# Macaron block on one core: last unit's scores in two bank pairs, reworked feed-forward stages, reordered side tasks

## The edit

- In the last unit the scores alternate between duos 0 and 1, and ScalarE, not VectorE, normalises the first three quarters of x for the second feed-forward. `EARLY` is reordered, with other PSUM banks for logits and choice.
- In both feed-forwards the relu writes all 128 rows of `hidden`, multiplied by a 0/1 column `own_rows`; GpSimd no longer zeroes. ScalarE and VectorE zero `blocks` at the start instead of GpSimd.
- Copies of the choice are split 2 and 2 between ScalarE and VectorE (3 and 1 before). Copies to `dispT` and `interT` walk their elements in another order.
- `PLAN` and `OPENING` place the side tasks elsewhere. The amount of arithmetic in attention is the same.

```diff
 PLAN = [
 
-    [("max 2 0 2, shift 1, max 2 0 1", "max 2 0 0"), ("", ""), ("max 2 2 0", ""), ("max 2 1 0, rowsum", "outproj")],
-
-    [("proj 3 0, proj 3 1, rowsum, split 3 0, split 3 1, out_weights", ""), ("", ""), ("", ""),
-     ("max 2 3 2", "max 3 3 3"), ("max 2 2 2, max 2 1 2", "max 2 2 1"), ("max 2 1 1", "max 2 3 1"),
-     ("max 2 3 0, colmax 2", ""), ("", "shift 2, max 3 0 3, outproj")],
-
-    [("max 3 3 2, rowsum, weights 0", "max 3 0 1"), ("", "max 3 0 0"), ("", "max 3 3 1, max 3 0 2, max 3 2 1"),
-     ("max 3 1 1", "max 3 2 0"), ("max 3 1 2, max 3 1 0", "outproj"), ("", ""), ("", "max 3 2 3"),
-     ("max 3 1 3, max 3 3 0", ""), ("max 3 2 2", "colmax 3"), ("proj 0 0", ""), ("", ""), ("shift 3", "")],
-
-    [("split 0 0, proj 0 1", "split 0 1, rowsum"), ("", ""), ("outproj", "proj 1 0"), ("max 0 0 0", "proj 1 1"),
-     ("split 1 0", ""), ("", "split 1 1"), ("", "max 0 1 0, max 0 3 0"), ("proj 2 0", ""),
-     ("proj 2 1, split 2 0", ""), ("", ""), ("split 2 1", ""), ("", "max 1 0 0, max 1 1 1"), ("max 0 2 0", ""),
-     ("colmax 0, max 1 0 1, max 1 3 0", "max 1 2 1"), ("max 1 1 0", "shift 0, max 1 2 0"), ("max 1 3 1", "colmax 1")],
+    [("max 2 0 0", "shift 1"), ("max 2 0 2", ""), ("max 2 1 0", ""), ("rowsum, max 2 2 0", "max 2 0 1, outproj")],
+
+    [("proj 3 0", "split 3 0, proj 3 1, rowsum"), ("", "split 3 1"), ("", ""), ("max 2 3 2", ""), ("", "max 2 2 2"),
+     ("max 2 1 2, max 2 3 0, max 2 1 1, max 2 2 1", "max 2 3 1"), ("", "colmax 2"),
+     ("max 3 3 3, out_weights", "max 3 0 0, shift 2, max 3 3 1, outproj")],
+
+    [("max 3 3 2, rowsum", "max 3 2 0, weights 0"), ("", "max 3 0 3"), ("max 3 1 1", ""),
+     ("max 3 1 0, max 3 0 1", "max 3 1 3, max 3 1 2"), ("", "outproj"), ("", "max 3 2 1"), ("", "max 3 0 2"),
+     ("max 3 3 0, max 3 2 3", "max 3 2 2"), ("", ""), ("proj 0 0", "colmax 3, shift 3"), ("", ""), ("", "")],
+
+    [("proj 0 1", "split 0 0"), ("", "split 0 1"), ("rowsum, outproj", "proj 1 0"),
+     ("max 0 0 0, proj 1 1", "split 1 0, max 0 1 0"), ("", "split 1 1"), ("", ""), ("max 0 3 0", ""),
+     ("proj 2 0", "max 1 1 1, split 2 0"), ("proj 2 1", ""), ("", ""), ("", ""), ("split 2 1", "max 1 0 0"),
+     ("max 0 2 0", "colmax 0"), ("max 1 1 0, max 1 2 0", "max 1 0 1, max 1 3 0"), ("shift 0, max 1 2 1", ""),
+     ("max 1 3 1", "colmax 1")],
 ]
 
 
-OPENING = ("turn 0, turn 1, proj 0 0, proj 0 1, turn 2, turn 3, proj 1 0, split 0 0, latents 0, split 0 1, "
-           "split 1 0, proj 1 1, latents 1, split 1 1, max 0 0 0, max 1 0 1, max 0 1 0, max 0 2 0, max 0 3 0, "
-           "colmax 0, shift 0, step 0, max 1 1 1, step 1, max 1 3 1, max 1 2 1, step 2, max 1 3 0, max 1 0 0, "
-           "max 1 1 0, step 3, proj 2 0, max 1 2 0, colmax 1, proj 2 1, split 2 0, split 2 1")
+EARLY = {0: [("zero", 0), ("zero", 1)],
+         1: [("ln", 0, 2)],
+         2: [("turn", 0), ("zero", 2), ("turn", 1), ("choose", 0)],
+         3: [("logits", 0)],
+         4: [("zero", 3), ("choose", 1)],
+         5: [("flip", 0)],
+         6: [("logits", 1)],
+         9: [("flip", 1)],
+         11: [("ln", 2, 1)],
+         12: [("turn", 2)],
+         13: [("choose", 2)],
+         14: [("logits", 2), ("flip", 2)]}
+
+
+OPENING = ("turn 0, turn 1, proj 0 0, proj 0 1, split 0 0, proj 1 0, split 0 1, split 1 0, proj 1 1, "
+           "split 1 1, turn 2, turn 3, max 0 0 0, latents 0, max 0 1 0, max 0 2 0, max 0 3 0, latents 1, "
+           "max 1 0 1, colmax 0, max 1 3 0, shift 0, max 1 2 1, max 1 1 1, max 1 0 0, max 1 3 1, step 0, "
+           "max 1 2 0, step 1, step 2, proj 2 0, max 1 1 0, proj 2 1, split 2 0, split 2 1, colmax 1, step 3")
...
     if isinstance(p, int) and p == PAIRS - 1 and at[0] == NC - 1 and at[1] > 2 and at[2] < 0:
-        return 0
+        return at[1] % 2
...
-    return 4 + c if f == 0 else 3
+    return 4 + c if f == 0 else 7 if c < 3 else 3
 
 
 def choice_bank(f, c):
-    return c if f == 0 else 2
+    return c if f == 0 else 4 if c < 3 else 2
...
             sp.wait_ge(duo_free[0], USES[0].total)
+            sp.wait_ge(duo_free[1], same_duo_before(TAIL, PAIRS))
             load_f1()
...
-            for c in range(NC):
-                nc.gpsimd.memset(blocks[:, TPC * c:TPC * c + TPC, :, :].bitcast(F32), 0.0).then_inc(blocks_zeroed, 1)
...
-            def zero_hidden(f):
-
-                for q in range(4):
-                    pool.wait_ge(inner_mm, 4 * f + q + 1)
-                    nc.gpsimd.memset(hidden[:, 4 * q:4 * q + 4, :, :], 0.0).then_inc(hidden_zeroed, 1)
-
...
-                    pe.wait_ge(wprep_out, 14)
 
                 for j in range(NE // 2):
+                    if f == 0 and j == 2:
+                        pe.wait_ge(wprep_out, 14)
...
-                                        pe.wait_ge(duo_free[1], same_duo_before(TAIL, PAIRS))
                                         pe.wait_ge(duo_free[2], USES[2].total)
+                                    else:
+                                        pe.wait_ge(xT_ready, 2 * NC + t[1])
                                     turn_xn(2, t[1])
...
+            pe.wait_ge(logit_sum, NC + 3)
             row_sums(ACCS * PAIRS, 1, 2 * SHIFTS.total, ROWSUMS.total - 1)
+            choice_copied(1, 2)
             dispatch(1, range(2, 4))
 
-            pe.wait_ge(logit_sum, NC + 3)
-            choice_copied(1, 2)
-            task(TAIL, ("outproj",), PAIRS, 0)
+            task(TAIL, ("outproj",), PAIRS, 1)
...
+            def normalize(c):
+
+                act.wait_ge(minus_mean_ready, c + 1)
+                for i in range(TPC * c, TPC * c + TPC):
+                    nc.scalar.activation(xn[:, i, :], x_sb[:, i, :], ACT.Identity, bias=minus_mean[:, i:i + 1],
+                                         scale=rstd[:, i:i + 1]).then_inc(xn_ready, 1)
...
                 act.wait_ge(perm_mm, NC * f + c + 1)
-                act.wait_ge(blocks_zeroed, NC * f + c + 1)
-                for r in range(3):
+                act.wait_ge(blocks_zeroed, NC if f == 0 else NC + c + 1)
...
-                    nc.scalar.copy(dispT[:, :, 4 * i:4 * i + 4].rearrange("p e r -> p r e"),
-                                   psum[:, dispatch_bank(f, i), :].rearrange("p (r e) -> p r e", r=QUADS)
+                    nc.scalar.copy(dispT[:, :, 4 * i:4 * i + 4],
+                                   psum[:, dispatch_bank(f, i), :].rearrange("p (r e) -> p e r", r=QUADS)
...
+            act.wait_ge(pool_const, 6)
+            for c in range(2):
+                nc.scalar.copy(blocks[:, TPC * c:TPC * c + TPC, :, :].rearrange("p t r e -> p (t r e)"),
+                               zero_col[:, :].broadcast_to([P, TPC * QUADS * P])).then_inc(blocks_zeroed, 1)
...
+                    act.wait_ge(own_rows_ready, 1 + NS)
                 for q in range(4):
 
                     act.wait_ge(inner_sum, 4 * f + q + 1)
-                    act.wait_ge(hidden_zeroed, 4 * f + q + 1)
                     for s in range(2):
-                        rows = slice(NF * s, NF * s + NF)
-                        nc.scalar.activation(hidden[rows, 4 * q:4 * q + 4, s, :],
-                                             inner[rows, 8 * q:8 * q + 8, :].rearrange("p (j e) g -> p j (e g)", e=2),
-                                             ACT.Relu).then_inc(inner_act, 1)
-                    if f == 0 and q == 1:
+                        nc.scalar.activation(hidden[:, 4 * q:4 * q + 4, s, :],
+                                             inner[:, 8 * q:8 * q + 8, :].rearrange("p (j e) g -> p j (e g)", e=2),
+                                             ACT.Relu, scale=own_rows[:, s:s + 1]).then_inc(inner_act, 1)
+                    if f == 0 and q == 0:
                         copy_value_weights(1)
-
+                    if f == 0 and q == 3:
                         act.wait_ge(wprep_out, 10)
                         nc.scalar.copy(w_hi[:, :, :], wall[:, :, 0, :]).then_inc(w_hi_ready, 1)
                 for j in range(0, NE // 2, 2):
                     act.wait_ge(interT_mm, 16 * f + j + 1)
-                    nc.scalar.copy(interT[:, :, 8 * j:8 * j + 8].rearrange("p g c -> p c g"),
-                                   psum[:, j % 4, :].rearrange("p (c g) -> p c g", g=G)).then_inc(interT_act, 1)
+                    nc.scalar.copy(interT[:, :, 8 * j:8 * j + 8],
+                                   psum[:, j % 4, :].rearrange("p (c g) -> p g c", g=G)).then_inc(interT_act, 1)
...
+                                    for c in range(t[1], t[1] + t[2]):
+                                        normalize(c)
...
+            nc.vector.memset(own_rows[:, :], 0.0).then_inc(own_rows_ready, 1)
+            dve.wait_ge(own_rows_ready, 1)
+            for quad in range(NS):
+                nc.vector.memset(own_rows[NF * quad:NF * quad + NF, quad:quad + 1], 1.0).then_inc(own_rows_ready, 1)
...
+                if k == 2 and c < 3:
+                    nc.vector.scalar_tensor_tensor(out=minus_mean[:, tiles], in0=meanvar[:, tiles, 0], scalar=-1.0,
```

(80 more changed lines are left out.)

## The program it belongs to

```python
def ffn(x, controller, f1, bias, f2):       # groups of 32 tokens, 32 experts x 4 sets, 32 hidden each
    logits = einsum('bgtd,des->bgtes', grouped, controller) + tie
    perm = (logits == max over the group's tokens)
    dispatched = einsum('bgtd,bgtes->bgesd', grouped, perm)
    inner = relu(einsum('bgesd,desf->bgesf', dispatched, f1) + bias)
    intermediate = einsum('bgesf,esfd->bgesd', inner, f2)
    return einsum('bgesd,bgtes->bgtd', intermediate, perm)
def attn(x, wq, w_kv_down, w_k_up, w_v_up, wo):   # 16 heads of 64, latent of 64, rotary q and k, causal
    probs = softmax(q @ k.T / 8 + causal); return (probs @ v) joined over heads @ wo.T
x = x + 0.5 * ffn(layernorm(x)); x = x + attn(layernorm(x)); x = x + 0.5 * ffn(layernorm(x))
```

## The kernel as it stood

| what | before |
|---|---|
| median time (3 runs) | 1142.11 us (1141.2 to 1146.28) |
| profiled execution, its span | 1150.15 us, 1148.4 us |
| TensorE, VectorE, GpSimd, ScalarE busy | 1010.6, 767.1, 699.3, 582.1 us (88%, 67%, 61%, 51%) |
| granted TensorE clock, mean | 0.936 |
| shares of the chain that ended last | PE 57%, POOL 13%, ACT 12%, DVE 12%, issue 6% |
| first product of the first feed-forward ends; second product starts in the chain | 46.40; 55.59 us |
| bias add of 128x512; relu of 32x512 on ScalarE, on VectorE | 0.69; 0.63, 0.91 us, four, eight and eight times |

### Profiler output for the unedited kernel

How to read it: one execution, slowest core, us unless ns; L and a number is a source line. 1 busy time by engine, 2 the same in 40 slices (tenths; PEclk the granted TensorE clock), 3 DMA queues, 4 the chain that set the end, 5 groups by cost and what they waited for, 6 DMA issues and landing times.

```text
span 1148.4 us, 20644 instructions
## 1 busy us (share of the span) xinstructions
PE 1010.6 (88%) x7614; PEld 607.9 (53%) x7614; DVE 767.1 (67%) x1251; ACT 582.1 (51%) x843; POOL 699.3 (61%) x591
## 2 busy tenths in 40 slices
PE   4686599998999899989998999899999998977768
PEld 2575355555555555455555554555555555543447
DVE  8668667576667676677667756775667576744575
ACT  4755354654465446543654465436543654344444
POOL 3301257595669566866696668656965695656530
PEclk9996699899999899999999989999999998997899
DMA  8020000000000000000000000000000000000301
GB/s 242 2 74 1 0 1 1 1 1 1 1 1 2 1 1 1 2 1 1 1 2 1 1 1 2 1 1 1 1 1 1 1 1 1 1 1 1 126 22 38
DMA packets 11520, 15.62 MB, mean 14 GB/s; under 512 B 2624, under 2 KB 7968, under 8 KB 11168
## 3 DMA queue, kind: packets, MB, share of 16 engines
q1 hardware_dynamic: 11424, 14.29, 4.0%
HBM read 13.24 MB, written 1.05 MB: 12 GB/s over the span
## 4 chain that ended last, share of the span: by engine, by line
PE 57%; POOL 13%; ACT 12%; DVE 12%; issue 6%; DMA 0%; ACTq 0%; DVEq 0%; POOLq 0%
PE psum L895 17%; PE psum L875 16%; POOL rowacc L578 11%; PE psum L811 6%; ACT probs L1154 6%; PE psum L856 4%; ACT psum L1129 4%; PE psum L843 3%; PE psum L730 2%; DVE x_sb L1411 2%; PE psum L794 1%; DVE row_max L1382 1%; PE psum L829 1%; POOL probs L561 1%; PE psum L643 1%
## 5 line engine op out<-in xcount | busy, mean ns | idle before, releaser
L578 POOL TENSOR_TENSOR rowacc<-probs,rowacc 128x1024 f32<-128x1024 f32 (+3 forms) x264 | 521.6, 1976 | 101.9 <-ACT probs L1154 80.5
L1154 ACT ACTIVATE probs<-psum 128x1024 f32<-128x1024 f32 (+1 forms) x320 | 283.0, 897 | 414.2 <-PE psum L895 382.9
L1382 DVE TENSOR_REDUCE row_max<-psum 128x2 f32<-128x1024 f32 (+3 forms) x320 | 328.7, 1061 | 121.3 <-PE psum L817 63.9
L875 PE MATMUL psum<-probs,latent 128*64 128x512 f32 (+3 forms) x1280 | 284.4, 568 | 0.0
L578 POOL TENSOR_TENSOR rowacc<-probs 128x1024 f32<-128x1024 f32 x24 | 57.2, 2383 | 185.0 <-ACT probs L1154 185.0
L1129 ACT COPY psum<-psum 32x512 f32<-32x512 f32 x256 | 141.4, 552 | 27.5 <-PE psum L794 21.8
L875 PEld LDWEIGHTS psum<-probs,latent 128*64 128x64 f32 x1280 | 82.3, 144 | 126.4 <-issue 114.3
L895 PE MATMUL psum<-q_hi,k_odd 64*128 64x512 f32 (+3 forms) x640 | 131.3, 412 | 17.7 <-ACT probs L1154 13.0
L895 PE MATMUL psum<-q_hi,k_even 64*128 64x512 f32 (+3 forms) x640 | 131.7, 413 | 12.9 <-ACT probs L1154 8.2
L895 PE MATMUL psum<-shift_rows,ones 64*128 64x512 f32 (+3 forms) x640 | 121.0, 374 | 0.0
L1411 DVE SCALAR_TENSOR_TENSOR x_sb<-psum,rinv,x_sb 128x128 f32<-128x128 f32 x256 | 72.0, 344 | 46.1 <-PE psum L843 45.0
(11 more groups left out here) (120 smaller groups left out, 1233.3 us busy)
## 6 DMA issues: line engine op xcount, KB each, us to landing
f_sb<-in_L_ffn_f_dram SPq DMA_DIRECT2D x2, 2048.0 KB, 9.5
x_sb<-in_L_attn_x_dram SPq DMA_DIRECT2D x4, 256.0 KB, 3.8
cos_sb<-in_rope_cos_dram SPq DMA_DIRECT2D x4, 256.0 KB, 4.3
sin_sb<-in_rope_sin_dram SPq DMA_DIRECT2D x4, 256.0 KB, 5.8
out_dram<-x_sb SPq DMA_DIRECT2D x4, 256.0 KB, 2.3
interT<-in_L_attn_wq_dram SPq DMA_DIRECT2D x1, 512.0 KB, 4.9
interT<-in_L_attn_wo_dram SPq DMA_DIRECT2D x1, 512.0 KB, 4.7
interT<-in_L_attn_w_k_up_dram SPq DMA_DIRECT2D x1, 256.0 KB, 5.6
```

The source lines that it names most:

```text
L578: nc.gpsimd.tensor_tensor(acc, slot[:, :, q0:512], before, ALU.add).then_inc(acc_done, 1)
L875: last = nc.tensor.matmul(psum[64 * h:64 * h + 64, 6, q0:512], latent[:, i, :], probs[:, (UNIT_START[b] + i) % SLOTS, h, q0:512], start=i ...
L1154: nc.scalar.activation(probs[:, (UNIT_START[b] + i) % SLOTS, :, q0:512], psum[:, 2 * duo:2 * duo + 2, q0:512], ACT.Exp, scale=DH ** -0.5). ...
L1382: nc.vector.reduce_max(row_max[:, :, tt, blk % 2, c:c + 1], psum[:, 2 * turn:2 * turn + 2, 0:n], AX_X).then_inc(duo_free[turn], 1)
```

## A guess before measuring

TensorE was taken to bound the kernel between head and tail, with larger gains where other engines end the waits. Terms 4 + 7 + 7.5 + 2.5 + 1.5 + 5 = 27.5 us took 1142.1 to about 1115 us, range 1101 to 1130.

## On the chip

The edit saved 5.0% of the run time.

The changed kernel takes 1085.54 us (1083.66 to 1088.04, 4 runs) against 1142.6 us: a ratio of 0.9497, 95% interval 0.9466 to 0.9529. That is 57 us less, twice the forecast 27.5 and outside the range of 1101 to 1130 us.

What follows compares the result with a forecast made beforehand.

Steps and rivals of the forecast that it cites:

- all pairs and the opening: Seven reordered pairs and the opening: the new order of side tasks wins 4 us together, a guess.
- at most 6 us per 120: Middle pair: TensorE is busy 113.77 of 120 us, so a new order can win no more than 6 us.
- The way to the other side: Seven pairs: the order costs 4 us each in waits, the clock falls in new gaps; 1149 us, slower 0.03.
- The relu without zeroing: Both feed-forwards: without GpSimd's zeroing the second product starts sooner; 7 us won in the first, 7.5 in the second.
- can start about 2.2 us after the first product: 48.6: First feed-forward: the second product needs only a bias add and two relus, so starts at 48.6 instead of 55.6.
- then runs 15.59 us without a break: Second product: 15.59 us unbroken in the first feed-forward; the same length assumed in the second, ending at 1124.3.
- The start and the dispatch: Start: VectorE no longer held up by GpSimd's zeroing, 2.5 us; dispatch: 2 and 2 split and new copy order, 1.5 us.
- The last unit: Last unit: two duos remove 5.2 us of exponential waits, normalisations on ScalarE take about 2 less; 5 of 7 us counted.

Runs made afterwards that it cites:

- the light additions: The kernel before, with GpSimd's running additions cut to 128 columns per head after the first of each unit: 1120.89 us, ratio 0.9782.

## Review

### Why the prediction was wrong

**The main cause: the new order of side tasks between the steps.** Put into the old kernel alone, it won 45 us (1100.77 against 1147.6 us, ratio 0.9607), of the change's 57. The prediction gave all pairs and the opening 4 us. It had found that TensorE was busy for 113.77 of 120 us in a middle pair, so that at most 6 us per 120 were to be had, and then replaced this bound with a guess. The step that failed is "a guess that may well come out at zero": no row stood behind it, though the list of TensorE's waits had one. Take the seven pairs of heads from GpSimd's addition for step 1 of unit 1 in the first pair to the same addition in the last. They went from 815.2 to 778.9 us, 5.2 us for each pair. TensorE's idle time in them fell from 49.0 to 26.4 us. Its waits for ScalarE's exponentials, which still read the bank pair that it needed next, fell from 35.0 to 9.1 us. The way to the other side, waits or clock that the new order adds, did not come.

**How the order does it, as far as shown.** With only the lists of units 1 and 2 new, the waits for exponentials fell to 12.5 us and the kernel won 14 us. With only the lists of units 3 and 0 new, they stayed at 34.1 us and it won 21 us. The second half takes the row sums of unit 2 two steps later, so that TensorE doesn't arrive before GpSimd is done; that move alone won 14 us (ratio 0.9875). The halves add up to 36 of 45 us; the difference is within the noise of the three measurements. What in the lists of units 1 and 2 removes the waits stays open. They are not thinner: the fullest gap between two steps holds five maxima, where it held three. Nor is it the choice of bank pairs by itself. Giving 13 tasks and steps of the old order other bank pairs cut the waits to 9.2 us just as well and made the kernel 42 us slower, as steps then waited for VectorE's splits; other choices were not tried. GpSimd's load, the obvious rival, is not what made TensorE idle: with its work halved, by leaving out part of its additions, the old order won 25 us, but the idle time in the seven pairs stayed at 45.4 us, and 20.6 us of the gain there were clock.

**The clock was left out, and it paid too.** Busy time of TensorE counts work at the low clock as busy, so the 6 us were not quite a bound: of the 5.2 us per pair, 3.2 were idle time and 1.4 clock. Length times one minus the granted clock fell by 10.0 us in the seven pairs. Over the whole kernel it is 72.2 us on average over 13 executions before and 61.5 over 4 after, and 60.8 (51 to 71) with the new order alone.

**The relu without zeroing: half right, and in part by luck.** Forecast were 7 and 7.5 us in the two feed-forwards; the new relu alone, put into the old kernel, won 8.7 us. The steps that failed are that the second product "can start about 2.2 us after the first product: 48.6", and that it "then runs 15.59 us without a break". The first was reckoned from 46.40 us, where only the first quarter of the first product was done; the product ended at 50.4 us.

- In the first feed-forward the whole change won 1.5 us. The second product now starts 6.45 us after the start of the first, where it was 10.3 before and 3.3 forecast: 3.8 us won. It then takes 17.95 us, not 15.59: after 16 matmuls TensorE stands still for 1.9 us. ScalarE still has two copies of value weights, six relus and one more copy to do before it can empty the banks, and those end at 53.1 us. Behind the pause the granted clock is 0.61 and 0.54 for 4 us, and the last 48 matmuls take 12.30 us. With the new relu alone they took 10.61, behind a pause of 0.3 us at a clock of 1.00, and this feed-forward won 3.9 us.
- In the second feed-forward 7.5 us came as forecast, but from two errors that cancel. The second product starts 5.1 us after the start of the first, where 3.4 were forecast, and it takes 14.03 us without a break, where 15.59 were forecast.

**The start and the dispatch: right in size.** Forecast 2.5 and 1.5 us; the first logits matmul of the chain starts at 14.01 instead of 16.04 us, 2.0 won, and from there to the first product it takes 27.7 instead of 29.3 us, 1.5 won. No run takes the edits of this stretch one by one. VectorE's operation on four columns took 4.82 us while GpSimd zeroed `blocks` (2.32 to 9.37 us) and takes 0.17 us without it. By the Trainium skill, GPSIMD Engine Reference, Specifications, GpSimd shares its SBUF interfaces with VectorE, and they contend where the VectorE instruction is in a 2-port mode or has two SBUF inputs. The trace agrees that the two contend; it doesn't show the mode.

**The last unit: right size, wrong cause.** Forecast 5 us, from two bank pairs and from the normalisation on ScalarE. It got 5.9 us shorter, 60.2 to 54.4. But with the new order alone, one bank pair and VectorE's normalisation kept, it was 53.6 us (one execution each). The order removed a wait of 5.1 us that TensorE had before the first transposes, for VectorE's sums into `x_sb`. The two edits did what they were meant to. The waits for exponentials, 5.6 us with the order alone, are gone. The third quarter's four normalisations, 5.19 us on VectorE beside GpSimd's additions in the kernel before, take 1.65 us on ScalarE. TensorE is idle for 7.5 us, against 9.1 with the order alone. What gave this back is the clock: TensorE is busy for 46.8 us, against 44.5 for as many matmuls with the order alone. The rows are length, busy time of TensorE, its weight loads, VectorE, ScalarE and GpSimd, then the granted clock:

```profile
975.00:980.00 5.00, 4.95 (x46) 4.20 (x47) 1.08 (x7) 4.01 (x9) 3.04 (x2) 0.94 0.00 0
980.00:985.00 5.00, 1.51 (x8) 0.96 (x6) 3.75 (x9) 4.58 (x8) 1.31 (x1) 0.50 0.00 0
985.00:990.00 5.00, 5.00 (x18) 1.92 (x16) 0.00 (x0) 2.13 (x3) 2.56 (x2) 0.53 0.00 0
```

The clock falls at 979.4 us, while TensorE is still busy behind its row sums and output product. Then TensorE stands still for 3.5 us, until ScalarE is through with eight normalisations, a table load of 1.28 us, an exponential and a copy. The clock stays low until 989.7 us, 10 us in all. With the order alone it falls at the same place, behind the row sums, TensorE pauses for 0.4 us, and the low clock ends after 3.4 us. The last unit as a whole ran at a granted clock of 0.84 after, and of 0.94 with the new order alone (0.83 before). That the pause kept the clock low is not shown by a run of its own; two bank pairs without ScalarE's normalisation were not tried.

**The tail.** The 8.9 us behind the last unit hold the 7.5 of the second feed-forward's products. Of the rest 1.1 us lie ahead of them, in the dispatch, where copies got shorter: the same 128x512 copies to `dispT` take 0.587 us on ScalarE and 0.688 on VectorE where they took 1.055 and 1.046, for which, with the 2 and 2 split, the forecast had 1.5 us in all and no duration. The two dispatch stages won 1.5 and 1.1 us.

### What to carry to other kernels

When TensorE is 95% busy in the steady part, the last 5% over many rounds can still be the largest term: read each wait of TensorE in one round, multiply by the rounds, and put that into the sum instead of a guess. Where several engines share a few PSUM bank pairs, a wait for the bank's last reader can be mended by the order of tasks, while a new bank assignment for the old order can cost more than it frees. Before calling an engine's product done, look at all its matmuls: the chain leaves it at the first one that someone waits for. Take a reduction's result some steps after the engine that feeds it has had time to finish, and look at the granted clock of a stretch before calling its gaps cheap.

### What the runs showed of the hardware

- **Write order of a copy.** PSUM to SBUF, 128x512 float32, before with single elements 256 bytes apart, after with four neighbours at a time. Before:

```profile
L1036 ACT COPY dispT<-psum 128x512 f32<-128x512 f32 x8 | 7.7, 1055 | 0.1
...
L1257 DVE COPY dispT<-psum 128x512 f32<-128x512 f32 x8 | 7.8, 1046 | 4.5 <-PE psum L683 4.5
```

  After:

```profile
L1289 DVE COPY dispT<-psum 128x512 f32<-128x512 f32 x8 | 5.3, 688 | 2.1 <-PE psum L687 2.0
...
L1052 ACT COPY dispT<-psum 128x512 f32<-128x512 f32 x8 | 4.5, 587 | 4.0 <-PE psum L687 4.0
```

  The columns behind the bar are busy us and ns of one. The strided reads from PSUM cost nothing that shows: copies of 128x512 with neither side strided take 0.586 us on ScalarE and 0.69 on VectorE in the same kernel. The scattered writes to SBUF did, 0.36 to 0.47 us each. The Trainium skill, SBUF — State Buffer, Door 1: The DMA port swizzle, gives SBUF lines of 16 bytes, four float32, and a penalty for each access that crosses to a new line; the trace agrees.
- **GpSimd's load and TensorE's clock.** Cutting GpSimd's busy time in seven pairs from 576.03 to 289.98 us left TensorE's idle time almost as it was (49.0 to 45.4) and cut the clock loss from 32.5 to 11.9 us. The mean granted clock of the executions says the same: 0.931 to 0.943 before, 0.948 to 0.952 with the light additions. What links the two stays open. Row sums are 16 matmuls of one column each, at 28 places in the seven pairs. Of the 15 stretches at the low clock before, 14 begin within 3 us of the start of row sums, and they hold 30.6 of the 32.5 us. Windows of a middle pair, with row sums from 322.04 us:

```profile
320.00:322.00 2.00, 1.56 (x9) 0.68 (x6) 0.38 (x1) 1.27 (x2) 1.90 (x4) 1.00 0.00 0
322.00:324.00 2.00, 1.96 (x18) 1.95 (x18) 0.00 (x0) 1.93 (x4) 0.00 (x0) 1.00 0.00 0
324.00:326.00 2.00, 2.00 (x12) 1.12 (x14) 1.82 (x3) 0.82 (x2) 0.00 (x0) 0.72 0.00 0
326.00:328.00 2.00, 2.00 (x12) 1.39 (x10) 1.67 (x4) 0.83 (x2) 1.68 (x1) 0.50 0.00 0
```

  TensorE waits 0.48 us for GpSimd, does the row sums, and about 1 us later runs at half clock, 1.2 instead of 2.4 GHz, though it is busy all the time. The other 14 row sums of the seven pairs have no low clock behind them, so they alone don't bring it about.
- **GpSimd's work slows VectorE.** With GpSimd's zeroing beside it, a relu of 32x512 on VectorE took 1.70 and 1.99 us in the chain of before, and 0.42 us once the zeroing was over; one of 128x512 takes 0.484 us in the changed kernel. Four normalisations of 128x128 took 5.19 us beside GpSimd's additions, and 1.12 us at the start of the same kernel, where GpSimd had none.
